# Expert biases taken out of the accumulation groups: the first layer's added in the gelu, the second's added to the token rows

**Profiler page.** The page is one execution under the profiler, slowest core; times in us unless marked ns, Lnnn a source line. Parts: engine busy times, 40 slices in busy tenths (PEclk is TensorE's granted clock), DMA queues, the critical chain, the costliest instruction groups (busy, mean ns, idle before and its releaser), DMA issues.

```text
span 571.5 us, 8211 instructions
## 1 busy us (share of the span) xinstructions
PE 547.2 (96%) x3015; PEld 456.8 (80%) x3015; DVE 342.9 (60%) x703; ACT 232.5 (41%) x378; POOL 147.4 (26%) x161
## 2 busy tenths in 40 slices
PE   3989999999999999999999999999999998999995
PEld 3989998898999999998889888888887786633342
DVE  6679888961866545784315387777776777300124
ACT  3645564410133334373235256676767614320000
POOL 5625666770346430000440000010100211000020
PEclk9989999998999999999999999999999999999999
DMA  8656657640064364363299412243449889199963
GB/s 305 225 138 170 164 153 217 201 150 1 0 190 132 130 231 142 115 217 110 76 269 261 149 38 75 75 116 106 116 140 333 263 333 360 52 396 404 413 216 113
DMA packets 33782, 104.26 MB, mean 182 GB/s; under 512 B 5424, under 2 KB 9712, under 8 KB 33744
## 3 DMA queue, kind: packets, MB, share of 16 engines
q1 hardware_dynamic: 28224, 89.95, 45.7%
q0 software_dynamic: 5376, 13.29, 9.0%
q10 hardware_dynamic: 144, 0.52, 0.3%
HBM read 96.58 MB, written 5.60 MB: 179 GB/s over the span
## 4 chain that ended last, share of the span: by engine, by line
PE 83%; DVE 8%; ACT 2%; issue 2%; DMA 2%; POOL 1%; DVEq 0%; ACTq 0%
PE ps L1633 37%; PE ps L2027 9%; PE ps L1862 6%; PE ps L1647 6%; PE ps L1747 6%; PE ps L1822 3%; PE ps L1812 3%; PE ps L1717 2%; PE ps L1698 2%; PE ps L1785 2%; PE ps L1831 2%; PE ps L1973 2%; DVE wsp L1010 1%; DMA tw<-in_type_weights 1%; PE ps L2075 1%
## 5 line engine op out<-in xcount | busy, mean ns | idle before, releaser
L1633 PE MATMUL ps<-big,wsp 128*128 128x384 f32 x1392 | 250.7, 338 | 3.9 <-DVE wsp L1010 3.4
L1633 PEld LDWEIGHTS ps<-big,wsp 128*128 128x128 f32 x1392 | 241.7, 189 | 7.9 <-issue 5.5
L1010 DVE TENSOR_TENSOR wsp<-raw,wsp 128x1024 fp32r<-128x1024 f32 (+1 forms) x86 | 105.4, 1235 | 43.6 <-ACT wsp L689 31.8
L689 ACT ACTIVATE wsp<-raw 128x1024 fp32r<-128x1024 f32 x76 | 79.0, 1053 | 33.1 <-PE ps L1785 10.1
L598 POOL DMA_INDIRECT edge_table<-ef,eidx x48 | 57.1, 1189 | 32.8 <-DMA edge_table<-ef,eidx 21.3
L697 ACT ACTIVATE big<-ps,bias 128x384 f32 (+1 forms) x32 | 18.6, 582 | 94.8 <-PE ps L1633 80.1
L1022 DVE SCALAR_TENSOR_TENSOR big<-ps,bias,big 128x384 f32 (+1 forms) x32 | 19.8, 617 | 42.8 <-ACT big L697 42.1
L837 ACT ACTIVATE work<-work,snm 128x384 f32<-128x384 f32 x48 | 28.9, 605 | 19.9 <-DVE snm L1279 19.9
L2027 PE MATMUL ps<-blocks 128*64 128x512 f32 x160 | 36.5, 598 | 0.1
L1647 PE MATMUL ps<-wsp,big 128*128 128x512 f32 x144 | 33.0, 390 | 0.0
L1747 PE MATMUL ps<-wsp,big 128*128 128x512 f32 x144 | 32.8, 389 | 0.0
(11 more groups left out here) (265 smaller groups left out, 706.2 us busy)
## 6 DMA issues: line engine op xcount, KB each, us to landing
raw<-in_w_stream SPq DMA_DIRECT2D x85, 512.0 KB, 3.6
blocks<-in_w_experts SPq DMA_DIRECT2D x64, 512.0 KB, 8.7
rowbuf<-in_rowb POOLq DMA_DIRECT2D x6, 512.0 KB, 6.7
raw_x<-in_w_stream SPq DMA_DIRECT2D x4, 512.0 KB, 5.9
slot_y<-rowbuf POOLq DMA_DIRECT2D x7, 256.0 KB, 6.0
tok<-in_x SPq DMA_DIRECT2D x3, 512.0 KB, 4.2
edges_a<-in_src_rows SPq DMA_DIRECT2D x8, 192.0 KB, 4.1
edges_a<-in_dst_rows SPq DMA_DIRECT2D x8, 192.0 KB, 5.3
```

The source lines that it names most:

```text
L689: nc.scalar.activation(w_split(slot if into is None else into, 0), raw[:, slot, :], ACT.Copy)\
L1010: return nc.vector.tensor_tensor(dst, value, hi.bitcast(F32), ALU.subtract)
L1633: ins = nc.tensor.matmul(ps[:, bank, 0:N], w_split(slot, a)[:, k * P:(k + 1) * P], moving[:, b, k, :], start=(k == 0 and n == 0), stop=(k ...
```

**Starting point.**

| what | value |
|---|---|
| median of three runs | 572.39 us |
| the profiled execution's span | 571.5 us |
| TensorE matmul busy | 547.2 us, 96% of the span |
| VectorE busy | 342.9 us, 60% |
| ScalarE busy | 232.5 us, 41% |
| GpSimd busy | 147.4 us, 26% |
| share of the chain that ended last | PE 83%, DVE 8%, ACT 2%, issue 2%, DMA 2% |

**Task.**

```python
    b, s, d = x.shape
    t = x.reshape(-1, d)
    logits = t @ switch_w + switch_b
    route_prob = jax.nn.softmax(logits, axis=-1)
    route_prob_max = jnp.max(route_prob, axis=-1)
    routes = jnp.argmax(route_prob, axis=-1)
    out = jnp.zeros_like(t)
    n_experts = w1.shape[0]
    for e in range(n_experts):
        h = jax.nn.gelu(t @ w1[e] + b1[e])
        y = h @ w2[e] + b2[e]
        mask = (routes == e)[:, None]
        out = jnp.where(mask, y, out)
    out = out * route_prob_max[:, None]
...
x = x + _L0_ffn_ref(_layernorm(x, axis=-1)[None], ...)[0]
```

**Modification.** The bias products that open the groups are gone, and the first weight product of each group starts it. The first layer's bias becomes the `bias` operand of the gelu: a column of 128 features for each expert and feature block, so that the gelu of 512 columns (128 of each feature block, 64 of each expert) becomes eight gelus of 64 columns, and each of 256 becomes four. The bias columns are loaded by eight small transfers as rows of 128 and turned by four VectorE transposes. The second layer's bias is computed for token rows: the one-hot matrix of the routes is turned (three TensorE transposes into PSUM, copied out by ScalarE and VectorE), six products with the bias rows give the bias of each token's expert, four of them between up(0) and up(1) and two between up(1) and down(0), and VectorE adds them, times the probability, to `tok` ahead of the expert results.

```diff
-B_MQ, B_MK, B_Q, B_K, B_V, B_IQ, B_IK, B_IV, B_G, B_U = 0, 8, 16, 24, 32, 40, 48, 56, 64, 67
-NBIAS = 70
+B_MQ, B_MK, B_Q, B_K, B_V, B_IQ, B_IK, B_IV, B_G, B_U, B_E = 0, 8, 16, 24, 32, 40, 48, 56, 64, 67, 70
+NBIAS = 70 + EXPERTS * F // P
...
+        b1_rows = rowbuf[0:EXPERTS * F // P, 1, HALF:HALF + P]
...
-        def two_hot(p):
-
-            return kp_row[:, p * P:(p + 1) * P]
+        def hot_rows(t):
+
+            return kp_row[:, t * P:(t + 1) * P]
+
+        late_hot = kp_row[:, N:N + SLOT]
 
         def x2t_banks(t):
...
+        def b2_bank(t, h):
+
+            return 4 + (2 * t + h) % 4 if t < 2 else 6 + h
...
+            for e in range(EXPERTS):
+                pool.dma_start(b1_rows[e * F // P:(e + 1) * F // P, :],
+                               b12[e, 0:F].rearrange("(k c) -> k c", c=P)).then_inc(b12_in, 16)
...
-            act.wait_ge(b12_in, 32)
+            act.wait_ge(b12_in, 16 * (2 + EXPERTS))
...
+            def gelu_parts(p, ks, rows):
+
+                for i, k in enumerate(ks):
+                    for s in range(2):
+                        b = B_E + (2 * p + s) * (F // P) + k
+                        first = i * P + s * SLOT
+                        ins = nc.scalar.activation(h_buf[p % 2][:, k * P + s * SLOT:k * P + (s + 1) * SLOT],
+                                                   rows[:, first:first + SLOT], ACT.Gelu_apprx_tanh,
+                                                   bias=bias[:, b:b + 1])
+                ins.then_inc(ht_act, 1)
...
-                nc.scalar.activation(h_buf[p % 2], ps[:, 2, :], ACT.Gelu_apprx_tanh).then_inc(ht_act, 1)
+                gelu_parts(p, range(F // P), ps[:, 2, :])
...
-                nc.scalar.activation(h_buf[(TWOS - 1) % 2][:, half * 2 * P:(half + 1) * 2 * P],
-                                     ps[:, 2 + half, 0:2 * P], ACT.Gelu_apprx_tanh).then_inc(ht_act, 1)
+                gelu_parts(TWOS - 1, range(2 * half, 2 * half + 2), ps[:, 2 + half, 0:2 * P])
...
+            act.wait_ge(hots_set, 1)
+            nc.scalar.activation(kp_row[0:EXPERTS, 0:N], ps[0:EXPERTS, 4, 0:N], ACT.Copy).then_inc(hots_set, 1)
+            act.wait_ge(b12_lo, 1 + P // 32)
...
-            then(nc.vector.tensor_scalar(slote[:, 2, 0:EXPERTS], eid, cst[:, C_EXP:C_EXP + 1], None, ALU.is_equal))
-            then(nc.vector.tensor_copy(slote[32:32 + EXPERTS, 2, 0:EXPERTS], slote[0:EXPERTS, 2, 0:EXPERTS]))
-            for first in (0, 32):
-                rows = slice(first, first + EXPERTS)
-                ins = nc.vector.tensor_copy(kp_row[rows, 0:EXPERTS * SLOT].rearrange("p (s n) -> p s n", n=SLOT),
-                                            slote[rows, 2, 0:EXPERTS].unsqueeze(2).to_broadcast([EXPERTS, EXPERTS, SLOT]))
-            ins.then_inc(hots_set, 1)
...
+            for j in range(P // 32):
+                nc.vector.transpose(bias[32 * j:32 * (j + 1), B_E:NBIAS], b1_rows[:, 32 * j:32 * (j + 1)])\
+                    .then_inc(b12_lo, 1)
...
+            def second_bias(t, h):
+
+                dve.wait_ge(b2_ready, 2 * t + h + 1)
+                part = slice(h * HALF, (h + 1) * HALF)
+                nc.vector.scalar_tensor_tensor(out=tok[:, t, part], in0=ps[:, b2_bank(t, h), :],
+                                               scalar=rt[:, R_PROB, t:t + 1], in1=tok[:, t, part],
+                                               op0=ALU.mult, op1=ALU.add).then_inc(b2_added, 1)
+
+            dve.wait_ge(hot_turned, 1)
+            nc.vector.tensor_copy(kp_row[32:32 + EXPERTS, 0:N], ps[0:EXPERTS, 4, 0:N]).then_inc(hots_set, 1)
             positions()
             routes()
+            for t in range(NT):
+                for h in range(2):
+                    second_bias(t, h)
+            dve.wait_ge(b2_added, 2 * NT)
             for p in range(TWOS - 1):
...
-            pe.wait_ge(got_done, 3)
+            pe.wait_ge(got_done, 4)
+            for t in range(NT):
+                ins = nc.tensor.transpose(ps[0:EXPERTS, 4, t * P:(t + 1) * P], hot_of(t).bitcast(F32), ident)
+            ins.then_inc(hot_turned, 1)
...
-            def products(bank, stationary, ks, last):
+            def products(bank, stationary, ks, first, last):
...
-                                               start=False, stop=(last and kk == 1))
+                                               start=(first and kk == 0), stop=(last and kk == 1))
...
-                nc.tensor.matmul(ps[:, p % 2, :], two_hot(p), b12r[:, 0:F], start=True, stop=False)
...
-                    products(p % 2, lambda k, s: slot_x(k, 2 * p + s), (2 * j, 2 * j + 1), j == RING - 1)
+                    products(p % 2, lambda k, s: slot_x(k, 2 * p + s), (2 * j, 2 * j + 1), j == 0, j == RING - 1)
...
-                    nc.tensor.matmul(ps[:, y_bank(p, h), :], two_hot(p), b12r[:, F + h * HALF:F + (h + 1) * HALF],
-                                     start=True, stop=False)
+                    if p == 1 and h == 0:
+                        pe.wait_ge(b2_added, 2 * NT)
...
-                    cols = slice(half * 2 * P, (half + 1) * 2 * P)
-                    nc.tensor.matmul(ps[:, 1 - half, 0:2 * P], two_hot(p), b12r[:, cols], start=True, stop=False)
...
-                for h in range(2):
-                    nc.tensor.matmul(ps[:, y_bank(p, h), :], two_hot(p), b12r[:, F + h * HALF:F + (h + 1) * HALF],
-                                     start=True, stop=False)
...
+            def second_bias(t):
+
+                for h in range(2):
+                    nc.tensor.matmul(ps[:, b2_bank(t, h), :], hot_rows(t), b12r[:, F + h * HALF:F + (h + 1) * HALF],
+                                     start=True, stop=True).then_inc(b2_ready, 1)
+
             pe.wait_ge(b12_lo, 1)
-            pe.wait_ge(hots_set, 1)
             up(0)
             pe.wait_ge(pos_done, 1)
+            pe.wait_ge(hots_set, 2)
+            pe.wait_ge(got_done, KT)
+            second_bias(0)
+            second_bias(1)
             for p in range(TWOS - 2):
                 up(p + 1, lambda: hidden(p))
+                if p == 0:
+                    pe.wait_ge(b2_added, 4)
+                    second_bias(2)
                 down(p, (lambda: hidden(TWOS - 2)) if p == TWOS - 3 else None)
             down(TWOS - 2)
             last_up(TWOS - 1)
@@ -2132,14 +2176,16 @@
 
```

More of the change, by code:

```diff
@@ L331, in graph_layer @@
         tri_set, hots_set = sem("tri_set"), sem("hots_set")
+        hot_turned, b2_ready, b2_added = sem("hot_turned"), sem("b2_ready"), sem("b2_added")
         x2t_half = sem("x2t_half")
@@ L445, in _ @@
                 if q == 1:
-                    sp.dma_start(bias[:], cols).then_inc(const_in, 16)
+                    sp.dma_start(bias[:, 0:B_E], cols).then_inc(const_in, 16)
                     sp.dma_start(cst[:, P:NCONST], consts[:, P:NCONST]).then_inc(const_in, 16)
@@ L1576, in _ @@
             with dve.If(over > 0):
+                then(nc.vector.memset(late_hot.bitcast(F32), 0.0))
                 then(nc.vector.tensor_copy(slote[32:32 + EXPERTS, 2, EXPERTS:SLOTS],
@@ L1590, in _ @@
                         rows = slice(first, first + EXPERTS)
-                        nc.vector.tensor_copy(kp_row[rows, 0:SLOT],
+                        nc.vector.tensor_copy(late_hot[rows, :],
                                               slote[rows, 2, EXPERTS + o:EXPERTS + o + 1].to_broadcast([EXPERTS, SLOT]))
@@ L2061, in down @@
                         products(y_bank(p, h), lambda k, s: h_buf[p % 2][:, k * P + s * SLOT:k * P + (s + 1) * SLOT],
-                                 (2 * j, 2 * j + 1), j == 1)
+                                 (2 * j, 2 * j + 1), j == 0, j == 1)
             def last_up(p):
@@ L2076, in last_up @@
                                                    slot_x(k, 2 * p + s), rows[k // 2][s][:, first:first + 2 * P],
-                                                   start=False, stop=(k == KT - 1))
+                                                   start=(k == 0), stop=(k == KT - 1))
                             if half and k % 2:
@@ L2133, in late_product @@
                 def late_product(o, bank, hot_bias, stationary, first, last):
-                    nc.tensor.matmul(ps[0:SLOT, bank, :], two_hot(0)[:, 0:SLOT].bitcast(F32), hot_bias.bitcast(F32),
-                                     start=True, stop=False)
+                    if hot_bias is not None:
+                        nc.tensor.matmul(ps[0:SLOT, bank, :], late_hot.bitcast(F32), hot_bias.bitcast(F32),
+                                         start=True, stop=False)
                     for j in range(first, last):
@@ L2141, in late_product @@
                                                    blocks[:, HOMES[j], kk * HALF:(kk + 1) * HALF],
-                                                   start=False, stop=(j == last - 1 and kk == 1))
+                                                   start=(hot_bias is None and j == first and kk == 0),
+                                                   stop=(j == last - 1 and kk == 1))
```

(2 more changed lines are left out.)

**Predicted.** The prediction took TensorE to bound the kernel from 495 us to the tail: 5.8 us removed, 2.3 us added and 0.25 us for the last gelus gave -3.2 us, so 569.2 us, range 568.0 to 570.8.

**After the run.** About level: a run takes 0.41% less time than it did.

| what | value |
|---|---|
| median after, 20 runs | 570.88 us (568.96 to 574.09) |
| median before, 20 runs beside them | 572.81 us (571.81 to 576.06) |
| ratio, with its 95% interval | 0.9959 (0.9946 to 0.9973) |
| the profiled execution's span, and its own time | 570.4 us, 572.08 us |
| TensorE matmul busy | 544.2 us, 95% of the span |

The kernel is faster by 0.41%, which is 2.35 us of 572.81; 3.2 us were forecast. The two medians themselves differ by 1.93 us. In the profile after, L2149 are the six new bias products, L2065 and L2110 the weight products, L966 the parted gelu, L1560 VectorE's copies of y, L1575 and L1568 its additions of rows and of `perm` products, L667 the stores of y rows and L659 the gathers that bring them back.

What follows compares the result with a forecast made beforehand.

Steps and rivals of the forecast that it cites:

- What the products cost: In TensorE's queue: one full bias product costs 0.57 us, a half-width one 0.47; those removed bring together 5.8 us.
- What the new products cost: In TensorE's queue: four added bias products in one run cost an estimated 1.2 us, two in another 0.8 us.
- Transposes against the product saved ahead of up(0): On TensorE: three added transposes cost 0.33 us; the bias product removed at up(0) saves about 0.3.
- The parted gelu: On ScalarE: 64-column parts about 0.2 us each, 0.12 to 0.17 apart; the last four end about 0.25 us later.
- What leaves its queue there leaves the time: From 495 us to the tail TensorE's products bound the kernel, so time off its queue shortens the kernel; sum -3.2 us.

Runs made afterwards that it cites:

- free rows: Gathers read expert weight rows and don't wait for the third store: 570.84 us, ratio 0.9952, on the kernel after; 573.35 us, ratio 1.0001, on the kernel before.

**Why the prediction was right in its direction, and what it mis-sized.**

The change makes the kernel 0.41% faster (ratio 0.9959, 0.9946 to 0.9973), 2.35 us; 3.2 us were forecast, and 569.2 us with a range of 568.0 to 570.8. The ratio applied to the earlier median of 572.39 us gives 570.0 us, inside that range; the plain median of 570.88 us, taken beside a reference of 572.81, lies 0.08 above it. The main cause of the gain is what the forecast named: bias products stood in the queue of TensorE, which for most of the expert stage sets the pace, and cost more than their columns. The change lets TensorE finish the last pair's w1 products 3.3 us sooner, counted from the start of the first pair's. Less came of it than forecast for two reasons: the gelu in parts of 64 columns cost TensorE 0.73 us where 0.25 were forecast, and the end of the kernel passed, in part, to the path of the y rows (the experts' results) through DRAM, which the forecast had left out; that cost 1.15 and 0.45 us up to the last addition in two profiles.

Below, up(0) is the first pair's block of w1 products, from whose start all times are counted, down(2) the third pair's block of w2 products, and last_up and last_down are the last pair's two blocks.

- **What the products cost.** Forecast: 0.57 us for each full bias product, 0.47 for a half one, 5.5 us over the eight full ones and the two of last_up. With all bias products left out and nothing else changed, TensorE reached the end of last_up 5.64 us sooner. Right. In the profile before, a 512-column bias product holds the queue for 0.43 us, and the sixteen weight instructions beside it take 3.58 us instead of 3.44. The Trainium skill, "TensorEngine Tiling (Array Packing)", section "Key Properties", says that a change of tiling mode drains TensorE. The traces agree in that the change of form costs time: the weight products load 64-column halves, the bias products 128 columns, and after the change four bias products in one run take 1.12 us (1.26 with the 0.14 by which the weight instructions behind them are stretched), where four among the weight products cost 4 x 0.57 = 2.3.
- **What the new products cost.** Forecast: 2.0 us for the six. The end of last_up lies 2.09 us later with them and one gelu over all columns (53.08 us after up(0)'s start) than without any bias product (50.99). Right.
- **Transposes against the product saved ahead of up(0).** Forecast: +0.33 and -0.3 us. Three transposes took 0.33 us, the bias product left out had taken 0.24, and the start of up(0) came 0.1 us later in sum. Right to 0.1 us.
- **The parted gelu.** Forecast: parts of 0.2 us, 0.12 to 0.17 us apart, so that the eight end just in time and the last four cost 0.25 us. They came 0.20 us apart, 0.32 us each: eight in 1.74 us, four in 0.92. This term was mis-sized. Whole gelus (512 or 256 columns at once, without the bias operand) let last_down start after 53.90 us instead of 54.63, so the parts with their bias operand cost TensorE 0.73 us, 0.2 of it ahead of down(2), where none was expected: the forty weight instructions around that point take 8.93 us with the parts and 8.73 with whole gelus. The Trainium skill, "ScalarE: Activation LUTs", section "What ACT_TABLE_LOAD costs", prices a bias given as a pointer with about 93 ns more than an immediate one, and lets back-to-back instructions overlap by about 93 ns; by these figures 64 columns are an estimated 0.33 us, 0.24 apart. The trace agrees on the first, with 0.32 us, and shows 0.20 for the second. The forecast had scaled down from gelus without a bias operand; how much of the 0.73 us is the operand's and how much the parting's, no run tells apart. Up to the last addition whole gelus alone bring 0.07 us, as TensorE then waits for the rows instead, and 0.74 us once the rows are freed too (68.39 to 67.65).
- **"What leaves its queue there leaves the time".** This is the step that failed: the forecast took TensorE's products for the only chain from the first expert to the tail. It held only as long as the rows of the first three pairs were back from DRAM in time. The first gather is issued 54.05 us after up(0)'s start before the change, and 54.39 and 53.98 after it; with no bias product at all, and TensorE 5.64 us ahead, it is issued after 54.00. Why it doesn't move is read from the transfers: the last weight block is issued 35.0 to 36.9 us after up(0)'s start in all profiles, with no trend by TensorE's speed (35.4 before, 35.7 after, 35.4 without bias products), and it lands 16.5 to 17.8 us after its issue, with the DMA engines full and near 410 GB/s; the store of the second pair's rows, 512 KB among them, takes 7.2 to 8.0 us, and after the change the next store waits for it. That next store, the third, shows it best: before the change it is issued 49.28 us after up(0)'s start, 2.7 us before the last weight block lands, and takes 3.9 us; without bias products it is issued 3.8 us sooner, takes 7.7 us and lands within 0.1 us of the last weight block. No run took the weight stream away, so that it is the stream that holds the stores is argued from these numbers, not shown; that the last pair's copies wait for the rows is shown. Before the change VectorE had added the rows of the second 128 tokens and waited 1.56 us for TensorE; that 1.56 us was all the slack, and 2.7 us were taken out of TensorE ahead of it. After the change the rows come last and TensorE waits for VectorE's copies, 1.13 us in one profile and 0.41 in another. With gathers that read other data and don't wait for the stores, the time from up(0) to the last addition falls by 1.15 and 0.45 us against those two profiles, while the same edit on the kernel before changes nothing (71.11 us both times). Up to the end of the execution it is less, 0.8 and 0.2 us, as part of the difference is levelled out in the last transfers of results to DRAM.

That the two paths run close to each other is also shown in the timed runs. Whole gelus alone took 571.39 us, free rows alone 570.84, both 570.35, beside 570.88 and 571.39 for the change in two sessions; at equal clock both together bring 1.1 us, with about 0.25 us of error, free rows alone 0.2 and whole gelus alone nothing. The last two are within their errors of each other, so what the late rows alone cost in the median run stays open between nothing and about half a microsecond.

In sum, from up(0)'s start to the last addition the two profiles of the change save 1.57 and 2.27 us: 3.3 us off TensorE up to the end of last_up, less 0.6 us for the last four gelus, less 1.15 or 0.45 us for rows that come late. Up to the end of the execution they save 2.0 and 2.6 us, which fits the 2.35 us of the timed runs.

**What to carry to other kernels.**

When a queue that sets the end is made shorter, look up what else ends within the same few microseconds and is anchored elsewhere: here the other path ended 1.56 us ahead, and with all bias products and their 5.6 us out of TensorE the kernel gained only 1.8. A small product between products of another form costs more than its columns (0.57 us here, and 0.28 each for four in one run), so gather such products into one run. Parting an instruction by columns is best priced by the measured spacing of instructions with the same operands, not by scaling a larger one.

**What the runs showed of the hardware that was not expected.**

The granted clock can fall where TensorE has stood still or worked thinly. Without bias products, after a wait of 3.37 us, the twelve `perm` instructions took 8.30 us instead of 5.40, and the granted clock of the stretch from 552 to 568 us was 0.79; with waits of 1.13 and 0.41 us, and of 1.78 with whole gelus, they took 5.40. So the time won on TensorE there was spent twice: last_down started 5.55 us sooner after up(0)'s start than in the kernel before, the wait for the rows took 3.37 us of it and the slower products 2.9, and the last addition ended 0.75 us later. What the kernel gained in the end, 1.8 us, it gained behind that: its additions came further apart, and the execution ended 2.6 us after the last of them instead of 5.1.

A fall is also seen in the routing stage, in the windows view (us, TensorE busy, granted clock, DMA share, GB/s), first the kernel before, then the kernel after:

```profile
480.00:487.00 7.00, 5.59 (x40) 1.00 0.88 357
```

```profile
480.00:487.00 7.00, 6.54 (x34) 0.54 0.79 321
```

At 0.54, near the lower of the two levels (1.2 GHz), six gather products took 2.76 us. The stage ahead is thin in both: small products with waits on VectorE between them, TensorE busy for 3.80 of the 5 us from 475 on before and for 3.56 after. Whether the change has a part in the fall is not shown: all five profiles of kernels with the change have it (0.51 to 0.68), the two of the kernel before and of it with free rows don't, but the kernel without bias products, whose code differs from the one before only from up(0) on, has it too (0.71), and the mean granted clock over all runs is 0.991 both before (52 runs) and after (32). It cost the profiled execution of the change 1.9 us from the last projection products to up(0) (21.2 us instead of 19.3, less the 0.1 of the transposes), and such falls, which come in some executions and not in others, are the likely source of the scatter between 568.5 and 574 us; the per-run clock shows the link (0.37 us for each 0.001), but not in which stage each run lost it.
